# Twelve idle matmuls instead of four ahead of the first transpose of a decoder block on eight cores

**Profiler page.** How to read it: one execution, slowest core, us unless ns; L and a number is a source line. 1 busy time by engine, 2 the same in 40 slices (tenths; PEclk the granted TensorE clock), 3 DMA queues, 4 the chain that set the end, 5 groups by cost and what they waited for, 6 DMA issues and landing times.

```text
span 112.7 us, 3586 instructions; the slowest of 8 cores (110.2 to 112.7 us)
## 1 busy us (share of the span) xinstructions
PE 99.2 (88%) x1431; PEld 64.0 (57%) x1431; DVE 75.4 (67%) x179; ACT 65.4 (58%) x108; POOL 42.0 (37%) x122
## 2 busy tenths in 40 slices
PE   6699999999999898697998998699969989989940
PEld 1268858777673453364665776426646656666620
DVE  4000995543596989999985254777987999855361
ACT  2404203334437258985989892464772999989400
POOL 7994039960113950502431111113046321630021
PEclk9999999999999999999999999958999999999996
DMA  2798913024995065820000000000000000000001
GB/s 68 149 221 279 260 28 131 14 93 125 184 214 96 3 229 100 184 59 0 6 0 6 0 6 0 0 0 6 0 0 0 6 3 0 6 0 6 6 0 47
DMA packets 6212, 7.14 MB, mean 63 GB/s; under 512 B 738, under 2 KB 5618, under 8 KB 6132
## 3 DMA queue, kind: packets, MB, share of 16 engines
q1 hardware_dynamic: 5872, 6.84, 25.1%
q10 hardware_dynamic: 292, 0.08, 0.3%
q0 software_dynamic: 32, 0.00, 0.0%
HBM read 5.19 MB, written 1.70 MB: 61 GB/s over the span
## 4 chain that ended last, share of the span: by engine, by line
PE 67%; issue 10%; ACT 9%; DVE 6%; DMA 3%; POOL 2%; POOLq 1%; SPq 0%; DVEq 0%
PE ps L516 11%; PE ps L425 8%; PE ps L467 7%; PE ps L490 5%; PE ps L484 4%; PE ps L454 4%; ACT probs L719 3%; DVE negmax L806 3%; PE ps L569 3%; PE ps L651 3%; DMA x<-in_x_dram 3%; PE ps L433 2%; ACT qst L725 2%; PE ps L563 2%; PE ps L623 2%
## 5 line engine op out<-in xcount | busy, mean ns | idle before, releaser
L719 ACT ACTIVATE probs<-ps 128x1024 f32<-128x1024 f32 x36 | 35.2, 1025 | 9.0 <-PE ps L484 6.9
L806 DVE TENSOR_REDUCE negmax<-ps 128x2 f32<-128x1024 f32 (+1 forms) x40 | 38.2, 1005 | 3.2 <-PE ps L467 2.8
L516 PE MATMUL ps<-probs,vp 128*32 128x128 f32 (+1 forms) x640 | 19.6, 265 | 0.0
L425 PE MATMUL ps<-idle 128*128 128x512 bf16 x41 | 15.3, 430 | 2.6 <-ACT probs L719 1.3
L516 PEld LDWEIGHTS ps<-probs,vp 128*32 128x32 f32 x640 | 15.0, 110 | 3.1 <-DVE negmax L806 0.5
L1030 POOL TENSOR_TENSOR rs<-ms,minushalf 128x1 f32<-128x1 f32 x8 | 4.5, 558 | 30.5 <-DVE ms L882 22.6
L425 PEld LDWEIGHTS ps<-idle 128*128 128x128 bf16 x41 | 3.9, 106 | 8.1 <-issue 2.5
L725 ACT CAST qst<-ps 3x256 bf16<-3x256 f32 x16 | 5.8, 360 | 3.3 <-PE ps L582 3.2
L467 PE MATMUL ps<-kstC,qst 64*128 64x512 bf16 x32 | 6.8, 423 | 0.8 <-ACT qst L744 0.8
L490 PE MATMUL ps<-qst,kstB 64*128 64x128 bf16 x128 | 6.0, 218 | 1.4 <-ACT probs L719 0.7
L490 PE MATMUL ps<-qst,kstC 64*128 64x128 bf16 x128 | 6.0, 218 | 0.5 <-DVE negmax L806 0.4
(11 more groups left out here) (139 smaller groups left out, 175.8 us busy)
## 6 DMA issues: line engine op xcount, KB each, us to landing
rows<-in_vectors_dram SPq DMA_DIRECT2D x1, 640.0 KB, 8.8
feed<-in_feed_dram SPq DMA_DIRECT2D x1, 512.0 KB, 7.4
sel<-in_c_sel_dram SPq DMA_DIRECT2D x1, 384.0 KB, 6.9
cross<-in_cross_dram SPq DMA_DIRECT2D x1, 384.0 KB, 10.3
k_parts_B<-ks SPq DMA_DIRECT2D x1, 384.0 KB, 2.9
kstB<-k_parts_B SPq DMA_DIRECT2D x2, 192.0 KB
k_parts_C<-ks SPq DMA_DIRECT2D x1, 384.0 KB, 3.1
kstC<-k_parts_C SPq DMA_DIRECT2D x2, 192.0 KB
```

What stands on the lines that cost most here:

```text
L425: nc.tensor.matmul(dst.rearrange("p (a b) -> p a b", b=P), idle[:, :], idle[:, :].rearrange("p (o b) -> p o b", o=1).to_broadcast([P, 4, P ...
L516: mm = nc.tensor.matmul(dst[32 * j:32 * j + 32, at:at + n], vp[i][:, 2 * t + c if s == "A" else c, 4 * quad + j, :], probs[t][:, src:src + ...
L719: ins = nc.scalar.activation(probs[t][:, n * 1024:(n + 1) * 1024].rearrange("p (g n) -> p g n", g=2), src, ACT.Exp, scale=SCALE)
L806: return nc.vector.tensor_reduce(dst, src, AX.X, ALU.max, negate=True)
```

**Timings so far.**

| | us |
|---|---|
| time, median of 2 runs | 115.14 (114.44 to 115.84) |
| the profiled execution's own time | 114.57 |
| its span, slowest core (core 2) | 112.7 |
| spans of the eight cores | 110.2 to 112.7 |
| TensorE busy | 99.2 (88%) |
| VectorE busy | 75.4 (67%) |
| ScalarE busy | 65.4 (58%) |
| GpSimd busy | 42.0 (37%) |
| idle matmuls, 41 in all | 15.3 |

**Reference program.**

```python
# x: 256 x 128, context: 512 x 128, 16 heads of 8
x = layernorm(x + mha(x, x, mask=(j <= i) & (i - j < 64), bias=slopes * (j - i)))
x = layernorm(x + mha(x, context))
x = layernorm(x + gelu(x @ w1 + b1) @ w2 + b2)
q, c = rmsnorm(x, g_q), rmsnorm(context, g_c)
out = rmsnorm(x + attention(q @ Wq, c @ Wk, c @ Wv) @ Wo, g_out)
```

**Change tried.** The count behind the first token goes from 4 to 12. The step XTA0 now runs twelve idle matmuls into bank 0 ahead of its wait for x. Nothing else is changed, and no result is touched, since the transpose overwrites the bank.

```diff
 ORDER = """
-LW XTA0@0+4 XTA1@1+1 KQA@01 vA@2 CN CTB@0 XA0.0@31 ...
+LW XTA0@0+12 XTA1@1+1 KQA@01 vA@2 CN CTB@0 XA0.0@31 ...
```

More of the change, by code:

```diff
@@ L64 @@
 ORDER = """
-LW XTA0@0+4 XTA1@1+1 KQA@01 vA@2 CN CTB@0 XA0.0@31 XA0.1@20 KB@4 XA1.1@31 MA0@0 xA1.0@45 SA0.1@12 SA0.0@67 MA1@1
+LW XTA0@0+12 XTA1@1+1 KQA@01 vA@2 CN CTB@0 XA0.0@31 XA0.1@20 KB@4 XA1.1@31 MA0@0 xA1.0@45 SA0.1@12 SA0.0@67 MA1@1
 PA0.2@2 PA0.3 rA0.1 PA0.0@6 PA0.1 SA1.0@12 rA0.0 DA0.0@6 DA0.1@7 SA1.1@45 wA0@7 OA0@1+1 NA0 PA1.0@4 PA1.1 RA1.0
```

**Forecast.** TensorE's own queue was taken as the bound: slopes later, but slopes and projections 2.8 instead of 5.54 us, values and context transposes about 1.4 instead of 1.9 to 2.7, so scores about 1.2 us earlier, mostly kept: 113.9 us, range 112.7 to 115.5.

**After the run.** The kernel now needs 0.62% less time.

| | before | after |
|---|---|---|
| time, median (lowest to highest), us | 115.11 (113.71 to 120.46), 29 runs | 113.86 (113.18 to 121.95), 30 runs |
| ratio to before, 95% interval | | 0.9938 (0.9911 to 0.9965) |
| profiled execution: its own time, us | 114.57 | 114.72 |
| its span, slowest core, us | 112.7 (core 2) | 112.8 (core 5) |
| median of the eight spans, us | 111.0 | 110.45 |

The kernel is faster by 0.6%: 0.0062 of 115.11 is 0.7 us, and the interval runs from 0.4 to 1.0 us. The two medians lie further apart (1.25 us), since they hold all runs, also those in which some cores ran at a lower granted clock and longer, while the ratio leaves those out; the ratio is the better measure of the change. The two profiled executions, one of each kernel, show no gain in their slowest core, so the spans of all eight have to be read.

What follows compares the result with a forecast made beforehand.

Steps and rivals of the forecast that it cites:

- "same" within 2%: Whole kernel: time within 2% of before, chance 0.83, against 0.12 for faster and 0.05 for slower by over 2%.
- TensorE reaches 2.4 GHz earlier: Start of kernel: every core rises from 1.2 GHz between 4.2 and 7.4 us, instead of about 9.5 to 12.6 us.
- a rise that comes no earlier than before: Losing case at the start: 2 us more low-clock work, 1.1 us after the rise, is left; time 116.3 us.
- The cost: Eight added idle matmuls: under 3.6 us, partly within the wait for x; slopes at about 7.4 us, or 6.2 if early rise.
- The values and context transposes: TensorE ahead of the scores: about 1.4 us together at the high clock instead of 1.9 to 2.7 us.
- the chain behind the scores is TensorE's and keeps most of the gain: From the scores on: TensorE's chain keeps most of the start's gain, about 1.2 us on the slowest core.
- the operands from the slopes to the values have landed before they are asked for: TensorE on core 2, from the slopes at 5.27 us for 5.54 us: unbroken work, no operand waited for.
- the early gain: Start of the scores: 10.3 to 11.6 us instead of 11.36 to 12.79, about 1.2 us earlier on the slowest core.

**Why the prediction was right, and where one step missed.**

The forecast was 113.9 us, about 1.2 us less than before, and "same" within 2% as by far the likeliest. Measured were 113.86 us against 115.11, and a ratio of 0.9938 (0.9911 to 0.9965).

**The cause, and it was forecast: TensorE reaches 2.4 GHz earlier.** With four idle matmuls the same eight 128-column f32 matmuls for the values took between 1.05 us (core 7) and 1.92 us (core 4), as the rise fell before or behind them, at about 9.5 to 12.6 us. With twelve, TensorE is busy from 0.98 us on with one gap of 0.40 us ahead of the slopes (the prediction had no gap), the slopes take 1.10 us instead of 2.04 on all eight cores and the values 1.05 us on all. The rise now falls inside or just behind the twelve, at about 3.5 us on core 6 to 6.1 us on core 1 (an estimate from how many of them start in each half microsecond); 4.2 to 7.4 us was forecast. So the slopes start 1.6 us later in the median (6.52 against 4.88) and the first mask matmul of the scores 1.2 us earlier (11.35 against 12.53): this early clock rise is the main cause of the measured gain of 0.7 us. The Trainium skill, "TensorE: Matmul & The Clock Gate", Part 1, puts it so: "the default state is throttled, and activity releases the throttle." The traces agree with the direction: the more of the array's work stood ahead, the earlier the fast durations appeared. The same part of the Trainium skill's page also says that the moment of the rise varies from run to run of one kernel. Here, with four idle matmuls, it varied by about 3 us between the cores of one execution.

**That a busy queue alone does not do it was shown by a run.** With the last eight idle matmuls cut from 128 rows to two, in the same place, of the same length, the slopes went back to 2.04 us, the first mask matmul came at 15.49 us instead of 11.35 in the median, and the kernel took 117.1 us against 114.65 of the kernel before. That run is also the price of the change without its benefit: 2.2%. The prediction named this way to lose, a rise that comes no earlier than before, and put it at 116.3 us; in the run the rise came later than before, at 13.3 us or later on seven cores, and the loss was larger.

**The cost was sized well.** The prediction put the slopes at 6.2 to 7.4 us; they started at 5.86 to 7.35 us. Part of the idle matmuls runs in the wait for x, and the rise halves the last of them, so twelve took 4.05 to 5.30 us in all, against 5.41 us at the low level. The values and context transposes were put at 1.4 us; where no load held them they took 1.6 us (before, 1.6 to 2.7 us, where the prediction reads 1.9 to 2.7). With twenty the clock was no better, the slopes started 2.3 us later still in the median, and the ratio was 0.999 (0.995 to 1.003).

**The step that missed: that the chain behind the scores is TensorE's and keeps most of the gain.** Two loads set limits that do not move with TensorE. The first is the context load. The prediction says that the operands from the slopes to the values have landed before they are asked for, and for these that stayed true; but it gave the context transposes right behind them their 1.4 us without asking when the context lands, at start times that it had moved forward itself. The load now held three of eight cores for 0.7 to 1.9 us, and the first mask, forecast at 11.6 us for the slowest core, came at 13.32 us on core 5 and at 12.09 on core 3; the median, 11.35, was as forecast. How long the wait on core 5 is was also chance: its load took 9.1 us from issue to landing in this execution and 6.3 us in that of the kernel before. The second is the chain of the stacked keys. GpSimd waits for a large load (until 17.4 us on core 5) ahead of its part in the key split, and the keys then go through memory and back. Five of eight cores waited for them, two did before. So the median core's lead of 1.2 us at 33 us was 0.6 us two microseconds later, and 0.55 us at the end. With GpSimd's wait moved behind the key split, no core waited for the keys. The step from four to twelve idle matmuls was then worth 1.60 us of the median span, all of the 1.58 us that it had gained by 33 us, and 1.5% of the time, or 1.7 us (ratios to the kernel before of 0.994 with four and 0.9791 with twelve), though from few executions: the interval of the latter ratio is 0.9725 to 0.9858.

**So the time was met better than the gain.** By the ratio the gain was 0.7 us (0.4 to 1.0), and 1.2 was forecast: the size of the early gain was right for the median core, what reaches the end was about half of it. That the predicted time agrees to 0.04 us is luck: the medians of all runs happen to lie 1.25 us apart. What the slowest core would give with an earlier context load was not tried.

**What to carry to other kernels.**

Idle matmuls at the start of a kernel pay while the wait that they fill is partly there anyway, and until the clock has risen; every one behind that point is added to the path (eight more than twelve moved the slopes back by 2.3 us here and brought nothing). Measure with the duration of one repeated matmul on every core, as it showed the level here where the granted clock of the profile did not. When a stretch of TensorE is made shorter, look up for each later operand when it lands, on every core: a wait that was nobody's before is the limit on the gain, and an engine that works in order and first waits for a load it needs much later can hold it.

**What the runs showed of the hardware that I had not expected.**

A matmul that uses two of 128 rows took as long as a full one, but did not bring the clock up: twelve idle matmuls took 5.41 us at the low level with the last eight on two rows. On seven of eight cores the rise came at 13.3 us or later, against 9.5 to 12.6 us before. The granted clock in the profile stayed at 9 tenths or more of full speed in every early slice, while durations stood at twice their later value (1.92 against 1.05 us for the values). And the load of the context, the same for all, took 4.4 to 9.1 us from issue to landing on the eight cores of the changed kernel, and 4.7 to 7.5 us before: it let core 5 start its transposes at 12.77 us and held core 0 not at all at 10.10 us, so the spread of landing times between the cores is larger than the whole gain of this change.
